# Reordering the start of a graph layer: early exponentials, split edge tables, early word loads, leading identity products

**Trace summary.** How to read it: one execution, slowest core, us unless ns; L and a number is a source line. 1 busy time by engine, 2 the same in 40 slices (tenths; PEclk the granted TensorE clock), 3 DMA queues, 4 the chain that set the end, 5 groups by cost and what they waited for, 6 DMA issues and landing times.

```text
span 484.9 us, 9375 instructions
## 1 busy us (share of the span) xinstructions
PE 455.0 (94%) x2648; PEld 384.7 (79%) x2648; DVE 398.8 (82%) x967; ACT 326.5 (67%) x783; POOL 178.8 (37%) x172
## 2 busy tenths in 40 slices
PE   2999999999899899999999999989999999999994
PEld 2878788789776577778877778878999999999983
DVE  5847835367797889997888888799999999999986
ACT  5286564623347868877888886368877887778761
POOL 2309500710400000000000000006899999999994
PEclk9999999999999999999999999999999999999997
DMA  8975342110024323332222220211011111100005
GB/s 305 363 251 188 93 132 67 47 41 1 1 89 108 100 66 99 99 101 67 67 67 70 79 63 29 83 34 55 2 32 34 34 33 33 34 11 3 1 0 212
DMA packets 34025, 38.73 MB, mean 80 GB/s; under 512 B 2350, under 2 KB 23246, under 8 KB 33968
## 3 DMA queue, kind: packets, MB, share of 16 engines
q1 hardware_dynamic: 33696, 37.69, 24.5%
q10 hardware_dynamic: 272, 0.36, 0.2%
HBM read 31.16 MB, written 6.89 MB: 78 GB/s over the span
## 4 chain that ended last, share of the span: by engine, by line
PE 71%; DVE 13%; ACT 5%; issue 5%; DMA 2%; DVEq 2%; SPq 1%
PE ps L1330 25%; PE ps L1620 20%; PE ps L1636 10%; PE ps L1426 5%; PE ps L1548 4%; DMA x_sb<-in_x 2%; DVE key_hot L1086 2%; PE ps L1346 1%; PE ps L1320 1%; PE ps L1480 1%; DVE lo_hot L1082 1%; PE ps L1417 1%; SPq L430 1%; DVE stats L897 1%; ACT w_h L594 1%
## 5 line engine op out<-in xcount | busy, mean ns | idle before, releaser
L566 POOL TENSOR_TENSOR up_s<-gate_s,up_s 128x512 f32<-128x512 f32 (+2 forms) x33 | 36.1, 1094 | 196.4 <-DVE up_s L1258 196.4
L1620 PE MATMUL ps<-xnT_h,t_w 128*128 128x384 f32 (+2 forms) x264 | 94.1, 357 | 1.2 <-DVE gate_s L1258 0.9
L1620 PE MATMUL ps<-xnT_l,t_w 128*128 128x384 f32 (+2 forms) x264 | 92.7, 352 | 0.0
L1330 PE MATMUL ps<-w_h,xnT_h 128*128 128x512 f32 (+1 forms) x160 | 66.8, 418 | 5.4 <-ACT ps L753 3.6
L575 POOL TENSOR_TENSOR accT<-down_s,accT 128x512 f32<-128x512 f32 (+2 forms) x62 | 68.0, 1099 | 10.0 <-ACT down_s L817 8.9
L1082 DVE TENSOR_TENSOR lo_hot<-iota,edge 125x256 f16<-125x256 f16 x122 | 51.5, 422 | 20.5 <-PE ps L1426 10.2
L1258 DVE SCALAR_TENSOR_TENSOR gate_s<-ps,sc,gate_s 128x512 f32<-128x512 f32 (+2 forms) x99 | 64.1, 648 | 1.1 <-ACT gate_s L817 0.5
L1258 DVE SCALAR_TENSOR_TENSOR up_s<-ps,sc,up_s 128x512 f32<-128x512 f32 (+2 forms) x99 | 64.0, 646 | 0.0
L1330 PE MATMUL ps<-w_l,xnT_h 128*128 128x512 f32 (+1 forms) x160 | 63.8, 399 | 0.0
L1330 PE MATMUL ps<-w_h,xnT_l 128*128 128x512 f32 (+1 forms) x160 | 63.5, 397 | 0.0
L1086 DVE TENSOR_SCALAR key_hot<-iota,edge 125x320 f16<-125x320 f16 x244 | 62.4, 299 | 0.1
(11 more groups left out here) (158 smaller groups left out, 987.4 us busy)
## 6 DMA issues: line engine op xcount, KB each, us to landing
piece<-in_L_ffn_w_gate SPq DMA_DIRECT2D x11, 256.0 KB, 3.9
piece<-in_L_ffn_w_up SPq DMA_DIRECT2D x11, 256.0 KB, 3.5
piece<-in_L_ffn_w_down SPq DMA_DIRECT2D x11, 256.0 KB, 3.8
raw_f<-in_L_ffn_w_gate SPq DMA_DIRECT2D x11, 256.0 KB, 2.8
raw_f<-in_L_ffn_w_up SPq DMA_DIRECT2D x11, 256.0 KB, 2.9
ternary_gate_up<-t_out SPq DMA_DIRECT2D x22, 128.0 KB, 3.0
raw_f<-in_L_ffn_w_down SPq DMA_DIRECT2D x11, 256.0 KB, 3.1
tb_w<-ternary_gate_up SPq DMA_DIRECT2D x11, 256.0 KB, 2.8
```

What stands on the lines that cost most here:

```text
L566: pool.tensor_tensor(up_s[:, full_of(t) % 3, 0:w], gate_s[:, full_of(t) % 2, 0:w], up_s[:, full_of(t) % 3, 0:w], ALU.mult).then_inc(hid_re ...
L1330: last = pe.matmul(out_, lhs(ql), rhs(qr), start=(n == 0 and not onto), stop=(n == 3 * len(pairs) - 1), skip_group_check=onto)
L1620: last = pe.matmul(group_rows(t, slot), t_w[:, j % 3, part, n, :], xnT[q][:, n, c0:c1], start=(q == 0), stop=(q == 1))
```

**Starting point.**

- time, median of 3 runs: 485.38 us (485.36 to 486.21)
- the profiled execution's own time: 486.72 us
- its span in the trace: 484.9 us
- TensorE products (PE) busy: 455.0 us, 94%
- VectorE (DVE) busy: 398.8 us, 82%
- ScalarE (ACT) busy: 326.5 us, 67%
- GpSimd (POOL) busy: 178.8 us, 37%
- chain that ended last: PE 71%, DVE 13%, ACT 5%, issue 5%
- mean granted TensorE clock: 0.995 of full speed

**Computes.**

```python
xn = _layernorm(x, axis=-1)
x = x + gnn(xn, src, dst, W_self, W_neigh, b) + linear_attention_mix(xn, w_qkv, w_proj, b_proj)
x = x + ffn(_layernorm(x, axis=-1), w_gate, w_up, w_down)

# in the mix:  kf = elu(k) + 1;  qf = elu(q) + 1
#   kv = sum over nodes of kf * v;  z = qf . (sum of kf);  out = qf . kv / (z + 1e-6)
# in the gnn:  neigh = segment_sum(xn[src], dst) / max(deg, 1)
#   h = leaky_relu(xn @ W_self + neigh @ W_neigh + b);  h / max(norm(h), 1e-12)
```

**Modification.** ScalarE takes the first two exponentials, and the copies and sums around them, ahead of the square roots of tiles 4 to 9, and VectorE makes the first two key features ahead of their reciprocals. VectorE's edge tables are built in two steps, beside two tiles. The group words are unpacked before the query loop and read in it from its start on. TensorE runs 48 products of the identity with itself before the first transposes, and makes the first tile's K in the order of the parts.

```diff
@@ -244,6 +244,7 @@
         T_BANK, K_BANK, V_BANK, ACC_BANK = 0, 2, 4, 6
         EDGE_BANK, RANGE_BANK = 0, 1
         ATT_BANK = 4
+        WARM = 48
         A_BANK, S_BANK = 6, 4
 
         def cols(i):
@@ -371,8 +372,9 @@
             return w_down.rearrange("(c p) f -> p c f", p=P)[:, :, j * P:(j + 1) * P]
 
         ATT_LAG, YT_LAG = 5, 7
+        MIX_LAG = CH * KC
         WORDS_AT = 6
-        MIX_LAG = CH * KC
+        WORDS_BESIDE = {-1: 4, 1: 4, 2: 1, 3: 2, 4: 1, 5: 2, 6: 2, 7: 2, MIX_LAG: 2}
 
         def load_word(eng, n):
 
@@ -643,8 +645,16 @@
             high_T(1, t_done, xnT, th_ready)
             first_high(V_)
             std(1)
+            k_exp(0)
+            high_T(2, t_done, xnT, th_ready)
+            v_copy(0)
+            k_exp(1)
             std(2)
-            for s in range(2, NT + 2):
+            v_copy(1)
+            abs_sums(0)
+            high_T(3, t_done, xnT, th_ready)
+            abs_sums(1)
+            for s in range(4, NT + 2):
                 if s < NT:
                     high_T(s, t_done, xnT, th_ready)
                 if s == 4:
@@ -945,12 +955,13 @@
             layer_norm(2)
             layer_norm(3)
             stats_of(2)
-            one_over_std(2)
             def edge_parts():
                 dve.wait_ge(edge_in, 32)
                 dve.tensor_scalar(edge_p[:, 0, :], edge_i[:, 0, :], P - 1, None, ALU.bitwise_and)
                 step(dve.tensor_scalar(edge_p[:, 1, :], edge_i[:, 0, :], 7, None, ALU.logical_shift_right))
                 dve.tensor_copy(edge_f[:, 0, :], edge_p[:, 0, :])
+
+            def edge_ranges():
                 dve.tensor_copy(edge_f[:, 2, :], edge_p[:, 1, :])
                 step(dve.tensor_copy(edge_f[:, 3, :], edge_i[:, 1, :]))
                 dve.scalar_tensor_tensor(out=edge_f[:, 1, :], in0=edge_f[:, 3, :], scalar=float(NT), in1=edge_f[:, 2, :],
@@ -1022,12 +1033,19 @@
             for s in range(2, NT + 2):
                 if s < NT:
                     low_T(s, th_ready, xnT, xnT_ready)
+                if s == 2:
+                    k_feature(0)
+                    k_feature(1)
+                    one_over_std(2)
                 if s + 2 < NT:
                     layer_norm(s + 2)
-                k_feature(s - 2)
+                if s >= 4:
+                    k_feature(s - 2)
                 abs_sums(s - 2)
                 if s == 5:
                     edge_parts()
+                if s == 6:
+                    edge_ranges()
                 if s == NT:
                     edge_columns()
                     window_units()
@@ -1133,6 +1151,12 @@
                 with dve.Else():
                     dve.sem_inc(a_low, 1)
 
+            def words_beside(s):
+                words.extend(load_word(dve, n) for n in range(len(words), len(words) + WORDS_BESIDE.get(s, 0)))
+
+            windows_out()
+            dve.wait_ge(e_reg, 1)
+            words_beside(-1)
             for s in range(NT + MIX_LAG):
                 if s < CH * KC:
                     q_feature(s)
@@ -1140,10 +1164,7 @@
                         abs_sums(PIECES - 1)
                     if s == 4:
                         scales()
-                if s == WORDS_AT:
-                    windows_out()
-                if WORDS_AT < s <= WORDS_AT + NT:
-                    words.extend(load_word(dve, n) for n in range(2 * (s - WORDS_AT - 1), 2 * (s - WORDS_AT)))
+                words_beside(s)
                 if ATT_LAG <= s < NT + ATT_LAG:
                     divide(s - ATT_LAG)
                 if YT_LAG <= s < NT + YT_LAG:
@@ -1337,6 +1358,15 @@
                                [(lambda q, k=k: left[q][:, k, cols(i)], lambda q, k=k: w_of(blk, q)[:, k, :])
                                 for k in range(KC)], parts, onto)
 
+            def first_rows():
+                for n, (ql, qr) in enumerate([(0, 0), (1, 0), (0, 1)]):
+                    pe.wait_ge(xnT_ready if ql else th_ready, 1)
+                    for k in range(KC):
+                        pe.wait_ge(k_low if qr else kv_high, k + 1)
+                        last = pe.matmul(ps[:, K_BANK, :], xnT[ql][:, k, cols(0)], w_of(K_, qr)[:, k, :],
+                                         start=(n == 0 and k == 0), stop=(n == 2 and k == KC - 1))
+                return last
+
             def kv_accumulate(i):
                 r = ROWS[i]
                 pe.wait_ge(kf_ready, i + 1)
@@ -1373,14 +1403,20 @@
                 pe.matmul(ps[0:1, EDGE_BANK, NWIN:2 * NWIN], wcol[:, 3:4], ident[0:NWIN, 0:NWIN], start=False, stop=True,
                           skip_group_check=True).then_inc(e_row, 1)
 
+            pe.wait_ge(ident_set, 1)
+            for _ in range(WARM):
+                pe.matmul(ps[:, K_BANK + 1, 0:P], ident16[:, :], ident16[:, :], start=True, stop=True, skip_group_check=True)
             pe.wait_ge(consts, 1)
             for s in range(NT + 3):
                 if 2 <= s < NT + 2:
                     i = s - 2
-                    pe.wait_ge(xnT_ready, i + 1)
                     if i >= 2:
                         pe.wait_ge(kf_ready, i - 1)
-                    node_rows(i, K_, K_BANK + i % 2, parts=k_low if i == 0 else None).then_inc(k_done, 1)
+                    if i == 0:
+                        first_rows().then_inc(k_done, 1)
+                    else:
+                        pe.wait_ge(xnT_ready, i + 1)
+                        node_rows(i, K_, K_BANK + i % 2).then_inc(k_done, 1)
                     if i >= 2:
                         pe.wait_ge(v_ready, i - 1)
                     last = node_rows(i, V_, V_BANK + i % 2, parts=v_low if i == 0 else None)
```

**Estimate beforehand.** TensorE was taken to bound the kernel where the change acts (busy 94% of the span). Gains of 1.2 + 1.0 + 1.1 + 1.2 = 4.5 us were to reach the end: 480.9 us expected, between 478.9 and 483.9.

**Outcome.** New time over old: 1.0095, so slower.

The change made the kernel slower: 490.44 us (488.97 to 491.79) against 485.97 us (485.36 to 486.44) beside it, a ratio of 1.0095 with a 95% interval of 1.0084 to 1.0107. I had forecast 480.9 us, between 478.9 and 483.9.

The account below looks back on a forecast made before the run.

Parts of the forecast that it names:

- the price of the words: Words moved into VectorE's 3.45 us idle before the first query feature: frees 1.6 us, overrun some 0.4 us, 1.2 us net.
- The lost clock: At the start, a risk: the quick pace of TensorE's products is lost again while it waits for x; no separate size.
- The attention stage: TensorE's 1.6 us wait for a divided tile beside the word loads, to be freed by moving the words earlier.
- quick first rows: Start: identity products bring the quick pace forward; V's low parts limit the end to near 17.5 us, 1.2 us gained.
- early key features: TensorE's 1.14 us wait for the first key feature, at 26.47 us: exponential ahead of the last roots, 1.0 us gained.
- split edge tables: Second wait on a key feature, behind VectorE's long edge stretch: in two steps it fits under a tile, 1.1 us gained.
- The way to the other side: Pace lost waiting for x; table loads and early words each open waits of a microsecond or two: about 487 us; slower 0.05.

**Why the prediction was wrong.**

The main cause of the loss: the small VectorE operations that unpack the group words were put where GpSimd works on the projection weights. Beside it they took 6.2 us instead of 1.2 us; four register reads of 2.85 us together followed; and all of it stood ahead of the first query feature, for which TensorE waited 7.9 us instead of 0.5 us, and lost its clock. With the words alone put back where they had been the kernel took 482.9 us instead of 490.4 us.

- **The step that failed** was the price of the words: a gain of 1.6 us, less an overrun of "some 0.4 us" of VectorE's idle gap ahead of the first query feature, 1.2 us net. The early words cost about 7.5 us. I took the gap of 3.45 us as free from its start and the unpacking at the pace that it had elsewhere. But the row of words comes from TensorE's products behind the first query product and arrived 1.33 us into the gap; the unpacking took 6.2 us and the reads 2.85 us, so the overrun was about 7.0 us. Behind a first copy of 0.23 us, the five lines of small operations, each on one partition and 10 to 40 elements, took 1.0 to 1.3 us where they had taken 0.16 to 0.25 us. Letting GpSimd start its subtractions only after the unpacking brought the stretch back to 1.2 us and the kernel to 485.15 us.
- **The mechanism could be read from the profile before.** GpSimd's eight subtractions ran there from 88.3 to 98.9 us, across the last 2.2 us of the gap that I counted as free (87.1 to 90.5 us). And VectorE's edge conversions, beside GpSimd's additions, took 1.3 to 1.4 us each; in the changed kernel two of them stand just behind those additions, which end there at 51.5 us, and took 0.28 us each. GpSimd's and VectorE's timelines of the kernel before, then VectorE's of the changed one:

```profile
41.31 10.60 POOL L543 TENSOR_TENSOR x_sb<-x_sb,bp_bc 128x512 f32<-128x512 f32 x8
...
88.29 10.60 POOL L534 TENSOR_TENSOR w_l<-raw_w,w_h 128x512 fp32r<-128x512 f32 x8 [2.35 <-ACT w_h L594]
```

```profile
49.39 1.38 DVE L954 CAST edge_f<-edge_p 80x250 f32<-80x250 int32 x1
```

```profile
51.56 0.28 DVE L965 CAST edge_f<-edge_p 80x250 f32<-80x250 int32 x1
```

- **What held the small operations.** The Trainium skill's page "SBUF — State Buffer", section "Who interferes with whom", says that the two engines share one pair of ports as an exclusive lock, and that whoever issues first holds it for its whole instruction while the other is blocked. The trace agrees: in the changed kernel GpSimd's subtractions began at 85.89, 87.16, 88.39, 89.62 and 90.84 us, about 1.24 us apart, and VectorE's five slow lines ended at 86.03, 87.26, 88.45, 89.68 and 90.99 us, each within 0.15 us after one subtraction gave way to the next, while the copy that reads PSUM took 0.23 us beside the first of them.
- **The reads** had no price of their own. The forecast overrun leaves 3.85 us for unpacking and reads, so some 2.6 us for four reads if the unpacking takes 1.2 us; they took 2.85 us, about 0.7 us each. So their length was about right, and only the room for them was not there. Moving them behind the first query feature gave 2.6 us (487.9 us).
- **The lost clock** I had only as a risk at the start of the kernel, where it did not happen. It happened ahead of the query products: after 7.9 us idle the granted clock was 0.50 (1.2 GHz) in the next 4.4 us, and 48 products took 14.1 us instead of 11.35. Filling that wait with 150 identity products alone, so that nothing useful came earlier, gave 488.5 us, 1.4 to 1.9 us less. The Trainium skill's page "TensorE: Matmul & The Clock Gate", section "What's actually happening", says that an idle TensorE goes back to the lower level, and the trace agrees.
- **The attention stage** gained what I forecast, and slightly more: 1.9 us against 1.6 us between the query products and the first projection. With GpSimd's subtractions held back until the unpacking was done and the first four reads moved behind the first query feature, that gain came through, but reads between the query features cost as much, and the time was 482.9 us, no better than with the words left where they had been.
- **The start was right.** I forecast 3.3 us from the quick first rows (1.2), the early key features (1.0) and the split edge tables (1.1). In the trace V of the first tile was done about 1.0 us earlier, the first key features added another 1.3 us, and the last V product, which ended at 83.4 us in the kernel before (its row of the chain stands below), ended 3.7 us earlier in all. The change without the early words measured 2.8 us (1.8 to 3.4). ScalarE's two further table loads cost TensorE nothing that the trace shows. These parts were not run one by one, so their shares are only read from the trace, and one trace is a loose measure: over the seven traces with this start, the last V product ended between 78.3 and 79.8 us. A part of the edge tables' gain was luck: two conversions came out of GpSimd's additions (0.28 us each instead of 1.4), which I had not counted on. The first tile's V was bounded by GpSimd's low weight parts, until 16.9 us, as forecast.

```profile
77.89 5.55 PE ps L1330 x24
```

- **The way to the other side** that I named, a lost pace plus early words that open waits, about 487 us, is in part what happened: the early words opened a wait and the pace was lost in it, but not in the wait for x, and no table load opened one. I gave a slower kernel 5%, and each new wait a microsecond or two where this one took 7.9 us.

**What to carry to other kernels.**

Before moving small VectorE work into an idle gap, look at what GpSimd does in that gap: a chain of small operations can pay one whole GpSimd instruction for each link (here 6.2 us instead of 1.2 us beside subtractions of 1.24 us). Price register reads too (0.7 us each on VectorE here), and don't put them ahead of an operation that TensorE waits for. A wait that empties TensorE costs more than its length: here 7.9 us of idle time took a further 2.7 us of slow products with it.

**What the runs showed of the hardware that was not expected.**

Waits of about 3 us came out differently for TensorE's clock. With GpSimd's subtractions held back, 3.2 us of idle time were followed by a granted clock of 0.57 over 4 us in the profiled execution, and the ten executions ran between 482.8 us at a mean clock of 0.996 and 486.3 us at 0.987. With the first part of the 7.9 us wait filled by 100 identity products, 2.9 us of idle time were followed by a clock of 1.00 in the profiled execution, while the other three, which have no trace, had mean clocks of 0.987 to 0.993. At the start of the changed kernel, 48 identity products between 2.1 and 6.8 us and eight transposes were followed by a gap of 2.25 us ahead of the first K products, and those were still quick: four of them took 1.21 us.
